# Attention with a mixture of experts on one core: stack loads spread over the last expert tiles, plain scores twelve steps ahead, maxima transposed in the sixth step

## The edit

`MT` moves from the second step of a unit (after step index 1) to the sixth (index 5), and two of the output products move by one step. The plain scores of a unit are made half in the second half of the unit two before it, half in the first half of the unit before it; until now all of them were made two units before. In the very first unit the first four steps make the eight pairs of the second unit (two a step) and the last four one pair a step. The rows of ones are loaded in two expert tiles instead of one and earlier, and the 24 loads of the stacks of units 1 to 3 at two a tile over the last twelve tiles instead of all in one. The unrolled loop of expert tiles makes one turn less, and more of its tiles are written out after it.

```diff
--- before.py
+++ after.py
@@ -51,10 +51,10 @@
 
 
 PLAN = {
-    (0, 1): ["MT"], (0, 2): ["OT"], (0, 4): ["NT0"], (0, 6): ["NT1"],
-    (1, 1): ["MT"], (1, 2): ["OT"], (1, 4): ["WO0"], (1, 6): ["WO1"],
-    (2, 1): ["MT"], (2, 2): ["OT"],
-    (3, 1): ["MT"], (3, 2): ["OT"],
+    (0, 2): ["OT"], (0, 4): ["NT0"], (0, 5): ["MT"], (0, 6): ["NT1"],
+    (1, 2): ["OT"], (1, 3): ["WO0"], (1, 5): ["MT"], (1, 7): ["WO1"],
+    (2, 2): ["OT"], (2, 5): ["MT"],
+    (3, 2): ["OT"], (3, 5): ["MT"],
 }
 EPI = ["OT", "NT0", "NT1", "WO0", "WO1"]
 LAST_BATCH = {"NT0", "NT1", "WO0", "WO1"}
@@ -272,6 +272,7 @@
         res_in, res_out = sems("res_in", "res_out")
 
         N_W = 15
+        ONES_AT = SLOT_TILES - 14
         STACK_DMAS = 8
         NEWTON = 3
         LN_LINKS, NEWTON_LINKS = TT + 4, 4 * NEWTON
@@ -333,7 +334,7 @@
 
             for s in (-2, -1, 0, 1):
                 step(s, s // 2, s)
-            turns = (SLOT_TILES - 4) // 8
+            turns = (SLOT_TILES - 4) // 8 - 1
             with eng.Fori(0, turns) as i:
                 for c in range(2, 10):
                     step(8 * i + c, 4 * i + c // 2, c)
@@ -343,9 +344,12 @@
         def pairs_ahead(kind, g, i):
 
 
-            if kind != "first" or g > 0:
-                return [(2, i)]
-            return [(1 + m // NP, m % NP) for m in (2 * i, 2 * i + 1)]
+            half = STEPS // 2
+            if i >= half:
+                return [(2, i - half)]
+            if kind == "first" and g == 0:
+                return [(1, 2 * i), (1, 2 * i + 1)]
+            return [(1, i + half)]
 
         def batches(eng, body):
             body(0, "first")
@@ -375,19 +379,21 @@
                 for m in range(4):
                     sp.wait_ge(qk_out[m], 32 * n)
 
-            def load_stack(a, g, halves=(0, 1)):
+            def load_stack(a, g, parts=range(STACK_DMAS)):
 
 
                 cols = bass.ds(a * T, T)
-                for r in halves:
+                for part in parts:
+                    r, n = part // 4, part % 4
                     hs = slice(HG * g + r, HG * g + HG, 2)
-                    q_pair = qk_scr[0, hs, :, :, cols].rearrange("h l d n -> (l d) h n")
-                    k_pair = qk_scr[1, hs, :, :, cols].rearrange("h l d n -> (l d) h n")
-                    q_hi, k_hi = (qk_scr[c, hs, 0, :, cols].rearrange("h d n -> d h n") for c in (0, 1))
-                    for row, j, src in ((0, 0, q_pair), (32, 0, q_hi), (16, 1, k_pair), (0, 1, k_hi)):
-                        row += 64 * r
-                        dst = stack[row:row + src.shape[0], g, j, :].bitcast(F32).rearrange("p (h n) -> p h n", h=HP)
-                        sp.dma_start(dst, src).then_inc(stack_in[g], 16)
+                    c = (0, 0, 1, 1)[n]
+                    if n in (0, 2):
+                        src = qk_scr[c, hs, :, :, cols].rearrange("h l d n -> (l d) h n")
+                    else:
+                        src = qk_scr[c, hs, 0, :, cols].rearrange("h d n -> d h n")
+                    row = 64 * r + (0, 32, 16, 0)[n]
+                    dst = stack[row:row + src.shape[0], g, c, :].bitcast(F32).rearrange("p (h n) -> p h n", h=HP)
+                    sp.dma_start(dst, src).then_inc(stack_in[g], 16)
 
             def load_max(b, g):
 
@@ -414,7 +420,7 @@
             def project(f, s, more):
                 if more in (1, 2):
                     qk_landed(1)
-                    load_stack(0, 0, (2 - more,))
+                    load_stack(0, 0, range(4 * (2 - more), 4 * (2 - more) + 4))
                 if has_back(f):
                     store_qk(f - 1, 0)
                     store_qk(f - 1, 1)
@@ -463,16 +469,16 @@
                 if c >= 1:
                     sp.wait_ge(y_done, s)
                     sp.dma_start(yg_scr[bass.ds(P * s - P, P), :], yt[:, (c - 1) % 2, :]).then_inc(y_out[(c - 1) % 2], 16)
-                if c == SLOT_TILES - 6:
+                if c == ONES_AT:
                     qk_landed(B)
+                if ONES_AT <= c < ONES_AT + 2:
                     for g in range(G):
-                        for r in range(2):
-                            rows = slice(64 * r + SROWS, 64 * r + TROWS)
-                            sp.dma_start(stack[rows, g, 1, :].bitcast(F32).rearrange("p (k n) -> p k n", n=P),
-                                         ones[0:TROWS - SROWS, :].unsqueeze(1).to_broadcast([TROWS - SROWS, HP * T // P, P])).then_inc(k_ones_in, 16)
-                if c == SLOT_TILES - 5:
-                    for g in range(1, G):
-                        load_stack(0, g)
+                        rows = slice(64 * (c - ONES_AT) + SROWS, 64 * (c - ONES_AT) + TROWS)
+                        sp.dma_start(stack[rows, g, 1, :].bitcast(F32).rearrange("p (k n) -> p k n", n=P),
+                                     ones[0:TROWS - SROWS, :].unsqueeze(1).to_broadcast([TROWS - SROWS, HP * T // P, P])).then_inc(k_ones_in, 16)
+                if SLOT_TILES - 12 <= c < SLOT_TILES:
+                    n = c - (SLOT_TILES - 12)
+                    load_stack(0, 1 + n // 4, range(2 * (n % 4), 2 * (n % 4) + 2))
                 if c == SLOT_TILES - 3:
                     sp.wait_ge(v_out, 16 * B)
                     load_v(0)
@@ -803,19 +809,20 @@
             def attention(b, kind):
                 for g in range(G):
                     u = G * b + g
-                    ahead = kind != "last" or g < 2
+                    def ahead(n):
+                        return kind != "last" or g + n < G
                     for i in range(STEPS):
                         if i == 0:
                             pe.wait_ge(max_in[g], 64 * b + 64)
                             if kind == "first" and g == 0:
                                 pe.wait_ge(stack_in[1], 16 * STACK_DMAS)
-                        if i == (STEPS // 2 if kind == "first" and g == 0 else 0) and ahead:
+                        if i == STEPS // 2 and ahead(2):
                             a = b if g < 2 else b + 1
                             pe.wait_ge(stack_in[(g + 2) % G], 16 * STACK_DMAS * a + 16 * STACK_DMAS)
                         score_t(b, kind, g, 2 * i)
                         score_t(b, kind, g, 2 * i + 1)
-                        if ahead:
-                            for n, k in pairs_ahead(kind, g, i):
+                        for n, k in pairs_ahead(kind, g, i):
+                            if ahead(n):
                                 score_pair(u + n, (g + n) % G, k)
                         if i >= 2:
                             attend(u, g, i // 2 - 1, i % 2)
@@ -1238,8 +1245,8 @@
             def attention(b, kind):
                 for g in range(G):
                     for i in range(STEPS):
-                        if kind != "last" or g < 2:
-                            for n, k in pairs_ahead(kind, g, i):
+                        for n, k in pairs_ahead(kind, g, i):
+                            if kind != "last" or g + n < G:
                                 maxima(G * b + g + n, g + n, k)
                         for name in uses(kind, g, i):
                             use(b, kind, g, name)
```

## The computation

```python
xn = layernorm(x)                       # x: 8 x 512 x 256, f32
# attention: 16 heads of 16, LoRA of rank 8 on q and v
q = xn @ Wq.T + bq + 4.0 * (xn @ Aq.T @ Bq.T); k = xn @ Wk.T + bk
v = xn @ Wv.T + bv + 4.0 * (xn @ Av.T @ Bv.T)
att = softmax(q k^T / 4) @ v;  att = att @ Wo.T + bo
# experts: 8, the best 2 of each token, 256 -> 256 -> 256
logits = xn @ router_w + router_b;  w, e = top_k(logits, 2);  w = softmax(w)
ffn = sum over the 2 of  w * ((silu(xn @ we_gate[e]) * (xn @ we_up[e])) @ we_down[e])
out = x + att + ffn
```

## Where the time went without the edit

| what | value |
|---|---|
| time, median of 3 | 841.04 us (838.6 to 846.5) |
| profiled execution: time, span | 846.96 us, 845.1 us |
| TensorE busy | 745.0 us (88%) |
| VectorE busy | 596.0 us (71%) |
| ScalarE busy | 422.5 us (50%) |
| GpSimd busy | 249.5 us (30%) |
| mean granted TensorE clock | 0.915 |
| maxima on VectorE (L1204), mean of one | 1224 ns |
| store of y (L465), issue to landing, median | 1.7 us |
| loads of the stack (L390), issue to landing, median | 2.9 and 3.0 us |
| 500 to 800 us: TensorE busy, VectorE busy, clock | 299.88 us, 270.05 us, 1.00 |

### One profiled run, no edit

One profiled execution on the slowest core, in us unless ns is written; L12 is line 12 of the kernel. 1 busy time (PEld: TensorE's weight loads), 2 busy tenths in 40 slices (PEclk: granted clock), 3 DMA queues, 4 the chain that ended last, 5 costly groups with the idle time before them and its releaser, 6 DMA issues.

```text
span 845.1 us, 17977 instructions
## 1 busy us (share of the span) xinstructions
PE 745.0 (88%) x4946; PEld 421.7 (50%) x4947; DVE 596.0 (71%) x1241; ACT 422.5 (50%) x881; POOL 249.5 (30%) x309
## 2 busy tenths in 40 slices
PE   4758686667689999999379999999999999999997
PEld 3434353332578888888233344444444444444443
DVE  4737465363457677777277898989899898989941
ACT  2324233221223333333134786778778687877874
POOL 1456455331000000000004540533608153260814
PEclk9969687777899999999765899999999999999999
DMA  7368778745333333333715352364544336454220
GB/s 232 121 178 246 246 222 248 225 158 149 97 117 100 105 106 99 102 107 103 141 62 114 78 145 71 102 148 114 127 126 121 92 101 148 114 126 126 70 71 26
DMA packets 74152, 109.49 MB, mean 130 GB/s; under 512 B 12260, under 2 KB 45190, under 8 KB 74118
## 3 DMA queue, kind: packets, MB, share of 16 engines
q1 hardware_dynamic: 56034, 81.26, 33.7%
q0 software_dynamic: 6144, 16.79, 7.8%
q10 hardware_dynamic: 11940, 11.04, 4.2%
HBM read 63.36 MB, written 45.09 MB: 128 GB/s over the span
## 4 chain that ended last, share of the span: by engine, by line
PE 70%; DMA 5%; SPq 4%; DVE 4%; issue 1%; ACTq 1%; ACT 1%; DVEq 0%
PE o_ps L792 18%; PE s_ps L736 16%; PE st_ps L780 15%; PE s_ps L695 7%; PE st_ps L685 3%; DMA v_aug<-in_wd 3%; PE s_ps L584 2%; PE st_ps L670 2%; PE st_ps L720 2%; PE st_ps L576 1%; SPq L390 1%; DVE nmax L1204 1%; SPq L448 1%; PE st_ps L677 1%; PE st_ps L751 1%
## 5 line engine op out<-in xcount | busy, mean ns | idle before, releaser
L958 ACT ACTIVATE probs<-st_ps 128x512 f32<-128x512 f32 x512 | 278.2, 596 | 121.5 <-PE st_ps L780 117.4
L1204 DVE TENSOR_REDUCE nmax<-s_ps 128x2 f32<-128x1024 f32 x248 | 302.6, 1224 | 23.8 <-PE s_ps L695 21.2
L792 PE MATMUL o_ps<-probs,v_aug 128*32 128x256 f32 x2048 | 169.5, 404 | 0.3 <-ACT probs L958 0.2
L780 PE MATMUL st_ps<-stack 50*128 50x512 f32 x512 | 145.1, 513 | 1.8 <-DVE nmax_lo L1182 1.1
L695 PE MATMUL s_ps<-stack 48*128 48x512 f32 x496 | 112.9, 422 | 1.8 <-DVE nmax L1204 1.8
L1296 POOL COPY v_aug<-v_st 128x256 f32<-128x256 f32 x32 | 12.7, 401 | 338.8 <-DMA v_st<-v_scr 230.2
L736 PE MATMUL s_ps<-wgu_hi,xgT 128*128 x288 | 105.4, 405 | 1.3 <-issue 0.6
L780 PEld LDWEIGHTS st_ps<-stack 50*128 50x128 f32 x512 | 58.6, 189 | 93.8 <-ACT probs L958 45.6
L792 PEld LDWEIGHTS o_ps<-probs,v_aug 128*32 128x32 f32 x2048 | 41.1, 109 | 96.0 <-ACT probs L958 52.5
L917 ACT ACTIVATE work<-s_ps 128x256 f32<-128x256 f32 x72 | 27.7, 384 | 120.8 <-PE s_ps L736 120.8
L1276 POOL DMA_INDIRECT xg_scr<-work,pos_b x64 | 64.3, 1004 | 60.8 <-DVE pos_b L1048 40.8
(11 more groups left out here) (147 smaller groups left out, 972.8 us busy)
## 6 DMA issues: line engine op xcount, KB each, us to landing
qk_scr<-stack SPq DMA_DIRECT2D x64, 256.0 KB
stack<-qk_scr SPq DMA_DIRECT2D x128, 128.0 KB, 2.9
work<-xg_scr SPq DMA_DIRECT2D x72, 128.0 KB, 2.0
yg_scr<-work SPq DMA_DIRECT2D x72, 128.0 KB, 1.7
work<-in_x SPq DMA_DIRECT2D x16, 512.0 KB, 4.3
stack<-qk_scr SPq DMA_DIRECT2D x128, 64.0 KB, 3.0
v_scr<-work ACTq DMA_DIRECT2D x8, 512.0 KB, 5.5
v_st<-v_scr SPq DMA_DIRECT2D x8, 512.0 KB
```

Source lines behind the costliest of these rows:

```text
L780: pe.matmul(st_ps[:, RING_BANK[(g, n)], :], stack[rows, g, 1, T * j + P * t:T * j + P * t + P], stack[rows, g, 0, T * j:T * j + T], start= ...
L792: last = pe.matmul(o_ps[32 * j:32 * j + 32, n:n + T // 2], v_aug[:, g, t, j, :], probs[:, t % 2, T * j + n:T * j + n + T // 2], start=(t = ...
L958: act.activation(probs[:, t % 2, T * j:T * j + T], st_ps[:, RING_BANK[(g, n)], :], ACT.Exp, scale=float(D) ** -0.5).then_inc(exp_done, 1)
L1204: dve.tensor_reduce(nmax[:, g % 2, :, k], s_ps[:, h:h + 2, :], X, ALU.max, negate=True).then_inc(max_done, 1)
```

## Expected

The prediction took TensorE as full in attention's steady state, so stalls at unit boundaries add time: 841 - 21 (start of attention) + 70 (stalls) = 890 us. It predicted 888 us, range 855 to 950.

## Measured

Change in run time: +12.3%.

The changed kernel takes 952.77 us (median of 4, 942.11 to 962.06) against 842.64 us before (838.6 to 846.5): 1.123 times the time, 95% interval 1.115 to 1.132. The profiled execution is the longest of the four, 962.06 us. The forecast was 888 us with a range of 855 to 950: the right way, and too small.

The account below looks back on a forecast made before the run.

Parts of the forecast that it names:

- The chain and its stalls: Unit boundaries: rows landed 5.6 us after the transpose, only two steps remaining, so TensorE stalls 2.9, 2.9, 2.3, 1.0 us.
- The sum at full clock: Attention's 31 unit boundaries: stalls of 9 us a batch add 70 us; nothing moves work off TensorE in return.
- The gain at the start: Expert to attention: spread loads take back 12 us less 1, fewer maxima 4, shorter low-clock stretch 5; together about 21.
- The clock: Attention units: idle gaps may bring back clock 0.50, a step then costing 2.16 us; upward risk, 950 us possible.
- The strongest way to the other side: Unit boundaries: rows land before TensorE asks, its two steps being longer after the gaps; no stalls counted, 822 us.

## Review

### Why the direction was right and the size wrong

**The main cause.** Moving the transpose of the maxima from a unit's second step to its sixth leaves two steps, about 3.0 us of TensorE's work at full clock, for a chain of 5.27 us from the transpose to the first score that needs its result: transpose, split on VectorE, four small loads issued one after the other, and the landing. With the plan of the steps alone changed in the kernel before, which itself takes 842.6 us, the time was 964.8 us (one execution). With the transpose alone moved one step back in the changed kernel it was 865.3 us (one execution) instead of 952.8 us. The loss has two parts: the waits themselves, 46 us in the profiled execution, and TensorE's clock, which the waits bring down, so that it stood at 1.2 GHz for about 42% of the attention stage. The second part is the larger one: the same 3407 matmuls of the stage were busy for 489.9 us instead of 410.3 us.

**The chain and its stalls: right.** The prediction had the rows of maxima landed 5.6 us after the transpose, and TensorE stalled for 2.9, 2.9, 2.3 and 1.0 us at the four unit boundaries of a batch. Measured at full clock: 5.27 us, and 2.3, 2.3, 1.6 and 0.4 us. Each stall came out 0.6 or 0.7 us shorter, since the chain was 0.3 us shorter and the two steps, 3.0 us instead of 2.7 us, as much longer. The chain's last part, from the issue of the fourth load to the matmul, took 1.88 us, near the low end of the 1.7 to 2.9 us that was taken from other transfers. The Trainium skill, "DMA: Bandwidth & Descriptors", section "Anatomy of one DMA — SWDGE (gpsimd) path", puts a fixed cost of about 2.0 us on a transfer of the GpSimd path, most of it the confirmation of the write; the 1.88 us measured here, on the sync engine's path and with 0.64 us of issue in them, agree in size.

**The sum at full clock: nearly right, by two errors that offset in part.** The prediction took 70 us of stalls. With the gaps closed by extra matmuls, so that the clock stayed at 1.00 in the steady state, the kernel took 900.5 us; with the loads spread and the transpose left in the second step it took 836.5 us. Both stood for about 40 us at the lower clock, at the start of attention. The difference, 64 us, is about what the late transpose costs without further falls of the clock. By estimate it is made of 6.5 us of wait a batch, 51 us in 7.75 batches, of 9.1 us in which the `o_ps` matmuls wait for ScalarE's copy after each boundary, and of what the filler overshoots.

**The gain at the start: mis-sized.** The prediction took 21 us: 12 from the wait of TensorE ahead of the last expert products, less 1 for the loads of ones, 4 from fewer maxima in the first unit, and 5 from a shorter stretch at low clock (the four add to 20). Spreading the loads alone gained 6 to 8 us. The wait of 12.99 us did go, and attention began 10.5 us earlier in that run and 12.4 us earlier in the changed kernel. But about 5 us of each lead were there before the first moved load was issued, and belong to no term of the prediction. The four loads of ones, 2.87 us of one queue in a tile of 2.54 us, cost TensorE 3.9 us in two tiles instead of 1. And 2.85 us of idle before the first score were new: 12.99 less 3.9 and 2.85 leaves 6 us. The stretch at 1.2 GHz did not get shorter at all: about 47 us after the start in the changed kernel, about 38 us before.

**The clock: the step that failed.** The prediction named the fall of the clock as a risk above its sum and put it at nothing in the sum itself; it even took back 5 us for the clock. The fall was the ordinary case: every execution of the changed kernel had a mean clock of 0.844 to 0.871 (before: 0.913 to 0.925), and every one was above 942 us. The proof that it is the clock, and that the gaps bring it down: with extra matmuls in the gaps, and the chain as long as before, the clock stayed at 1.00 from 500 us on, and the time fell from 952.8 to 900.5 us. So at least 52 of the 110 us lost are the clock's. Worked out from the trace it is more: about 230 us of the stage ran at 1.2 GHz against about 38 us before, a step costs 2.16 us there instead of 1.24 us, and 192 us at that pace are 82 us lost; the busy time of the same matmuls grew by 79.6 us. From the profiled execution of before, 847.0 us, less 12.4 for the earlier start, plus 46 of waits and 82 of clock, come 963 us, against the 962.06 us of the profiled execution after. The evidence was in the trace of before: 13 us of idle ahead of attention were followed by 0.50 for some 10 us, then by 0.98 for 6 us, and then, after a wait of 1.05 us and shorter ones on VectorE, by 28 us in which TensorE was almost always busy and yet stayed slow (timeline, then windows, of the kernel before):

```profile
442.49 0.50 PE L780 MATMUL st_ps<-stack 50*128 50x512 f32 x1 [1.05 <-DVE nmax_lo L1182]
...
447.45 0.79 PE L780 MATMUL st_ps<-stack 50*128 50x512 f32 x2
...
449.61 0.79 PE L780 MATMUL st_ps<-stack 50*128 50x512 f32 x2
```

```profile
446.00:451.00 5.00, 5.00 (x30) 1.60 (x32) 4.79 (x9) 2.19 (x6) 0.00 (x0) 0.50 0.00 0
...
466.00:469.00 3.00, 3.00 (x20) 1.20 (x16) 1.72 (x2) 1.08 (x2) 0.00 (x0) 0.50 0.57 179
```

A fall outlasts its gap by far. Priced from that, a fall that lasts one unit of eight steps costs 7 us, and a stall at nearly every unit offers some thirty occasions for one.

The Trainium skill, "TensorE: Matmul & The Clock Gate", section "A second HAM failure mode: psum-queue depth-cycling", tells of a kernel in which short idles of TensorE between groups of matmuls make the clock swing between its two levels. By that section this case would be expected to swing, and the trace agrees: the windows of the changed kernel's attention stage show mean clocks of 0.74 to 0.90 from 460 us on, between the levels 0.50 and 1.00.

**The strongest way to the other side** had been that the rows land in time, as in the first unit of the kernel before, where the transpose already stood in the sixth step without a wait. It did not hold: there TensorE, at the lower clock for most of the two steps and still waiting on VectorE, took 6.7 us from the transpose to the next unit, more than the chain needs. In the changed kernel the same is seen: at the four boundaries whose transpose ran at the lower clock the wait was 0.48 us at most. But the other 27 transposes ran at full clock, and the rows came late to them all.

**What stays open.** How much the kind of work in a gap counts. A filler of 1.65 us on 48 rows that left mostly 0.35 to 0.75 us open did not hold the clock (943 us), while gaps of up to about 1 us without any filler did not lower it (865 us). Closing the gaps on 48 rows (905.5 us) or on 128 rows (900.5 us) could not be told apart. Nor is it known why a long wait now and then lowers nothing, as 2 of 20 did in the changed kernel, or what makes a fall last 3 us or 31 us.

### What to carry to other kernels

When work that feeds a transfer is moved later, count the whole chain to its consumer, the issue of each transfer included (here 4 x 0.7 us on one queue), against the work that remains between them; a step of 1.24 us was worth 87 us here. When a stall comes back again and again in a stream that keeps TensorE full (here 1.5 to 2.3 us in three of four units, a unit being 13 to 21 us), take the lower clock into the likeliest case and not into the tail, since it more than doubled the price of the stalls here. To separate the two, fill the gap with useless matmuls: if the time falls though work was added, the clock is the cause.

### What the runs showed of the hardware that was not expected

- Waits of TensorE of 1.5 to 2.3 us, in three of four units, took the mean clock of the attention stage from 0.96 to 0.79: 18 of 20 such waits were followed by 3 to 31 us at 1.2 GHz. With the transpose a step earlier, waits of up to about 1 us took nothing from it in the steady state (1.00 in three windows of 100 us); with matmuls on 48 rows filling most of each gap, nine waits of 0.36 to 0.74 us were followed by a fall all the same.
- The response is steep: 87 us for a shift of the transpose by 1.24 us, of which 32.4 us (46.2 less 13.8) are waits (one execution with the earlier transpose).
- Adding 214 matmuls, 60 us of TensorE's busy time, made the changed kernel 52 us faster.
- The clock's fall feeds back on the stall: at 1.2 GHz two steps take 4.3 us and more, and almost hide the chain of 5.3 us, so that at the four boundaries in such a stretch the waits were 0.48 us at most.
- A load of 4 KB from 8 partitions into one took 0.64 us of the sync queue to issue, a load of a tile of 128 KB 0.34 us.
